# Regrouping a gated decay update and splitting its layer-norm moments in halves, ahead of a routed FFN

## The edit

The decay layer no longer writes normed rows. `decayed` is scaled by the gate's tanh when ScalarE copies it from PSUM. The mean is subtracted and the product with `decayed` is taken in one instruction for each block, which needs no root; the root enters in the update, `sq * rstd + x`, again one instruction for each block. The moments and roots of both norms, and F3's rows, go in halves: both halves' moments, both halves' products, then the update of half 0 and its new moments, the same for half 1, then the rows of half 0 and of half 1. Three semaphore counts are renumbered.

```diff
-L3 = Ffn("l3x", 22, None, 20, 18, None, None)
-F3 = Ffn("f3", 24, 22, 21, 19, None, 4)
+L3 = Ffn("l3x", None, None, 20, 18, None, None)
+F3 = Ffn("f3", 22, 22, 22, 20, None, 4)
...
-            def inverse_root(m, n):
+            def inverse_root(m, first, n):
+                cut = slice(first, first + n)
                 pool.wait_ge(moments_ready, m + 1)
-                pool.tensor_tensor(rstd[:, 0:n], ve[:, 0:n], neg_half[:, 0:n], ALU.pow).then_inc(rstd_ready, 1)
+                pool.tensor_tensor(rstd[:, cut], ve[:, cut], neg_half[:, cut], ALU.pow).then_inc(rstd_ready, 1)
...
-            inverse_root(L3.m0, NB)
-            inverse_root(F3.m0, NB)
+            for blk in (L3, F3):
+                for th in range(NH):
+                    inverse_root(blk.m0 + th, 4 * th, 4)
...
             def decayed_out():
                 for th in range(NH):
                     act.wait_ge(set_pe, PE_SET["decay"][th])
-                    act.activation(decayed[:, 4 * th:4 * th + 4, :], bank[2 + th][:, :].rearrange("p (b k) -> p b k", k=P), ACT.Copy).then_inc(set_act, 1)
+                    act.activation(decayed[:, 4 * th:4 * th + 4, :], bank[2 + th][:, :].rearrange("p (b k) -> p b k", k=P), ACT.Copy,
+                                   scale=tgs[:, 3:4]).then_inc(set_act, 1)
...
-                if blk is L3:
-                    for th in range(NH):
-                        cut = slice(4 * th, 4 * th + 4)
-                        dve.wait_ge(xn_ready, blk.a0 + th + 1)
-                        dve.tensor_tensor(sq[:, cut, :], xn[:, cut, :], decayed[:, cut, :], ALU.mult).then_inc(l3_mul, 1)
-                    for th in range(NH):
-                        cut = slice(4 * th, 4 * th + 4)
-                        dve.wait_ge(l3_mul, th + 1)
-                        dve.scalar_tensor_tensor(x[:, cut, :], sq[:, cut, :], tgs[:, 3:4], x[:, cut, :], ALU.mult, ALU.add).then_inc(l3_done, 1)
+            def last_moments(th, ready):
+                cut = slice(4 * th, 4 * th + 4)
+                dve.wait_ge(*ready)
+                for b in range(4 * th, 4 * th + 4):
+                    m = dve.bn_stats(st6[:, b, :], x[:, b, :])
+                link(m)
+                for b in range(4 * th, 4 * th + 4):
+                    m = dve.bn_aggr(mv[:, b, :], st6[:, b, :])
+                link(m)
+                dve.tensor_scalar(ve[:, cut], mv[:, cut, 1], EPS, None, ALU.add).then_inc(moments_ready, 1)
+
+            def decay_products(th):
+                for b in range(4 * th, 4 * th + 4):
+                    m = dve.scalar_tensor_tensor(sq[:, b, :], x[:, b, :], mv[:, b, 0:1], decayed[:, b, :], ALU.subtract, ALU.mult)
+                m.then_inc(l3_mul, 1)
+
+            def add_decayed(th):
+                dve.wait_ge(l3_mul, th + 1)
+                dve.wait_ge(rstd_ready, L3.m0 + th + 1)
+                for b in range(4 * th, 4 * th + 4):
+                    m = dve.scalar_tensor_tensor(x[:, b, :], sq[:, b, :], rstd[:, b:b + 1], x[:, b, :], ALU.mult, ALU.add)
+                m.then_inc(l3_done, 1)
+
+            def last_rows(th):
+                dve.wait_ge(rstd_ready, F3.m0 + th + 1)
+                for b in range(4 * th, 4 * th + 4):
+                    m = dve.tensor_scalar(x_row[:, b, :], x[:, b, :], mv[:, b, 0:1], rstd[:, b:b + 1], ALU.subtract, ALU.mult)
+                m.then_inc(xn_ready, 1)
+
+            def last_norms():
+                for th in range(NH):
+                    last_moments(th, (ffn_done, 7))
+                for th in range(NH):
+                    decay_products(th)
+                for th in range(NH):
+                    add_decayed(th)
+                    last_moments(th, (l3_done, th + 1))
+                for th in range(NH):
+                    last_rows(th)
...
             low_rank()
-            normed_inputs(L3)
-            normed_inputs(F3)
+            last_norms()
             route_f3()
             gated_mixture()
```

More of the change, by code:

```diff
@@ L593, in _ @@
             attention(SECOND, -1)
-            inverse_root(F1.m0, NB)
+            inverse_root(F1.m0, 0, NB)
             def gather(blk, j):
@@ L622, in _ @@
             attention(THIRD)
-            inverse_root(F2.m0, NB)
-            inverse_root(L3.m0, NB)
-            inverse_root(F3.m0, NB)
+            inverse_root(F2.m0, 0, NB)
+            for blk in (L3, F3):
+                for th in range(NH):
+                    inverse_root(blk.m0 + th, 4 * th, 4)
             pool.wait_ge(stored3, 16 * 2 * NH)
@@ L1641, in normed_inputs @@
             def normed_inputs(blk):
-                if blk is L3:
[L1644 to L1648, removed]
+                ready = [(resid_done, blk.r0 + b + 1) for b in range(NB)]
                 variance([(ready[b], x[:, b, :]) for b in range(NB)])
@@ L1652, in normed_inputs @@
                 dve.wait_ge(rstd_ready, blk.m0 + 1)
+                rows = x_row if blk is F1 else xn
                 for b in range(NB):
[L1654 to L1657, removed]
+                    m = dve.tensor_scalar(rows[:, b, :], x[:, b, :], mv[:, b, 0:1], rstd[:, b:b + 1], ALU.subtract, ALU.mult)
```

## The computation

```python
def _layernorm(x, axis=-1, eps=1e-05):
    m = jnp.mean(x, axis=axis, keepdims=True)
    v = jnp.var(x, axis=axis, keepdims=True)
    return (x - m) / jnp.sqrt(v + eps)
...
def _L3_xattn_ref(q, k, v):
    kv = jnp.swapaxes(k * v, 0, 1)
    def step(r, kv_t):
        r = DECAY * r + kv_t
        return (r, r)
    _, rs = jax.lax.scan(step, r0, kv)
    return q * jnp.swapaxes(rs, 0, 1)
...
x = x + jnp.tanh(g_ffn[2]) * _L2_ffn_ref(_layernorm(x, axis=-1), ...)
x = x + jnp.tanh(g_xattn[3]) * _L3_xattn_ref(_layernorm(x, axis=-1), ctx_1024, ctx_1024)
x = x + jnp.tanh(g_ffn[3]) * _L3_ffn_ref(_layernorm(x, axis=-1), ...)
```

## Baseline

| | us |
|---|---|
| median of 3 runs | 658.6 |
| lowest, highest | 656.32, 662.84 |
| the profiled execution | 661.38 |
| its span in the profile | 659.6 |
| VectorE busy | 359.6 (55%) |
| TensorE busy, matmul | 524.0 (79%) |
| GpSimd busy | 164.5 (25%) |

### One profiled run, no edit

How to read it: one execution, slowest core, us unless ns; L and a number is a source line. 1 busy time by engine, 2 the same in 40 slices (tenths; PEclk the granted TensorE clock), 3 DMA queues, 4 the chain that set the end, 5 groups by cost and what they waited for, 6 DMA issues and landing times. The chain is left out here.

```text
span 659.6 us, 12624 instructions
## 1 busy us (share of the span) xinstructions
PE 524.0 (79%) x4432; PEld 375.7 (57%) x4432; DVE 359.6 (55%) x1041; ACT 254.8 (39%) x514; POOL 164.5 (25%) x202
## 2 busy tenths in 40 slices
PE   3898999998899899979984688389995713399991
PEld 2566666665666555746643577156653213299991
DVE  4556686766455378776655211356554174466532
ACT  2255665545345632346551132135553501122331
POOL 3104261526221010010000474200000000355641
PEclk9999999989899999999995599679998575599996
DMA  8334222122122000123302476122220002499963
GB/s 239 69 84 110 61 53 67 43 56 61 30 55 62 6 1 0 27 67 77 74 17 64 156 237 200 41 52 61 58 58 1 0 0 65 150 329 306 301 189 107
DMA packets 69377, 59.91 MB, mean 91 GB/s; under 512 B 8674, under 2 KB 59620, under 8 KB 69316
## 3 DMA queue, kind: packets, MB, share of 16 engines
q1 hardware_dynamic: 65124, 52.93, 28.6%
q0 software_dynamic: 2432, 4.99, 2.8%
q10 hardware_dynamic: 1760, 1.19, 0.6%
HBM read 35.62 MB, written 4.59 MB: 61 GB/s over the span
## 5 line engine op out<-in xcount | busy, mean ns | idle before, releaser
L1260 ACT ACTIVATE probs<-bank 128x512 f32<-128x512 f32 x160 | 95.5, 597 | 104.4 <-PE bank L802 103.2
L1518 DVE TENSOR_REDUCE neg_max<-bank 128x4 f32<-128x512 f32 x160 | 107.3, 687 | 24.2 <-PE bank L783 22.5
L783 PE MATMUL bank<-k_blk,q_st 128*128 128x512 f32 x160 | 86.1, 543 | 5.8 <-issue 2.6
L800 PE MATMUL bank<-q_blk,k_st 128*128 128x512 f32 x160 | 81.8, 511 | 0.8 <-DVE max_t L1524 0.6
L802 PE MATMUL bank<-max_t,selm 128*128 128x128 bf16 x640 | 65.1, 225 | 0.0
L812 PE MATMUL bank<-probs,v_pad 128*32 128x128 f32 x1280 | 59.4, 282 | 4.3 <-ACT probs L1260 4.2
L802 PEld LDWEIGHTS bank<-max_t,selm 128*128 128x128 bf16 x640 | 37.2, 100 | 38.5 <-issue 37.6
L736 PE MATMUL bank<-qk_hi,sel 128*128 128x256 f32 x144 | 43.6, 326 | 12.8 <-POOL qk_lo L521 4.9
L601 POOL DMA_INDIRECT x_slot<-table,gather_of x38 | 36.8, 969 | 54.1 <-issue 30.0
L812 PEld LDWEIGHTS bank<-probs,v_pad 128*32 128x32 f32 x1280 | 27.6, 108 | 28.6 <-ACT probs L1260 14.6
L535 POOL COPY v_pad<-v_st 128x128 f32<-128x128 f32 x32 | 11.4, 357 | 127.6 <-PE bank L812 116.4
(11 more groups left out here) (322 smaller groups left out, 1063.9 us busy)
## 6 DMA issues: line engine op xcount, KB each, us to landing
q_blk<-q_st SPq DMA_DIRECT2D x160, 64.0 KB, 2.1
k_blk<-k_st SPq DMA_DIRECT2D x128, 64.0 KB, 2.0
w_all<-in_w SPq DMA_DIRECT2D x16, 512.0 KB, 4.5
hid<-in_w SPq DMA_DIRECT2D x15, 512.0 KB, 5.0
w_all<-in_w SPq DMA_DIRECT2D x8, 256.0 KB
hid<-in_w SPq DMA_DIRECT2D x8, 256.0 KB, 4.5
ctx_t<-in_w SPq DMA_DIRECT2D x4, 512.0 KB
table<-x_row SPq DMA_DIRECT2D x6, 256.0 KB, 2.6
```

The costliest lines, as they stand in the source:

```text
L783: pe.matmul(dst[:, :], q_st[:, q.e, g, :], k_blk[:, q.e, g, :], start=not mask, stop=True, skip_group_check=True).then_inc(s_ready, 1)
L800: pe.matmul(dst[:, :], k_st[:, q.u.k % 2, q.e, g, :], q_blk[:, q.e, g, :], start=not mask, stop=False, skip_group_check=True)
L1260: act.activation(probs[:, g, :], SHIFT[g % 2][:, :], ACT.Exp, scale=q.u.layer.scale).then_inc(exp_done, 1)
L1518: dve.tensor_reduce(neg_max[:, q.e, QUAD * g:QUAD * (g + 1)], SCORE[g % 2][:, :].rearrange("p (h k) -> p h k", h=QUAD), AX_X, ALU.max, neg ...
```

## Timing with the edit

Run time stayed within half a per cent, down by 0.45%.

With the change the kernel takes 656.25 us (median of 20 runs, 652.2 to 659.61); before it is 659.37 us in as many runs beside it. The ratio of the runs is 0.9955, with a 95% interval of 0.9935 to 0.9976: about 3.0 us less, between 1.6 and 4.3 (the two medians differ by 3.1). The profiled span is 654.5 us instead of 659.6, but only part of that difference belongs to the change, as the following rows show.

A forecast was written before the change was run, and what follows sets the result against it. VectorE, with GpSimd's roots between, was taken to bound the 15.27 us stretch. The new order ends the rows at 545.3 instead of 548.2, 2.9 us earlier: 658.6 - 2.9 = 655.7 us, range 651.8 to 660.0.

The forecast's parts named there:

- Hidden roots: Decay layer and last FFN norm: the decay layer's two roots run beside the products, which end at 538.0 us.
- Fewer instructions: Decay layer on VectorE: eight products and eight updates of 128x128 take 4.3 us instead of 4.8 for rows and broad operations.
- Halves: Moments of both norms: cutting adds fixed cost; four columns take 1.45 us up to the root's start, eight take 2.60.
- Both idle waits gone: VectorE's two 1.75 us waits for eight-column roots vanish; the last root ends near 544.2 us, as rows 0 do.
- The rest moves forward whole: Behind the last rows: transposes, router, token map, gathers, expert tiles and output are unchanged and move forward by 2.9 us.
- The scale in the earlier copy: ScalarE's earlier copy: the scale that goes into it costs no new instruction.
- Contention as the way to slower: Four roots beside VectorE, both stretched by memory contention: at 1 us each, 4 us go back, giving 659.7 us.

## Review

### Why the prediction was right, and which of its terms were off

The prediction was 655.7 us, within 1% of before; 656.25 was measured, and a gain of 3.0 us (1.6 to 4.3) where 2.9 was forecast. It started from 658.6 us, the median of three runs; twenty gave 659.37. The main cause of the gain is that VectorE no longer stands still for GpSimd's roots. Before, it waited twice for a root of eight columns, 1.75 us each, 3.50 us in all; with the change 0.22 us of waiting is left. The rest of the stretch, work and the short gaps in it, did not get less: 15.27 - 3.50 = 11.77 us before, 12.38 - 0.22 = 12.16 us after. So 3.28 us of waiting went, 0.39 us of work and gaps came, and the stretch from the first statistics to the last FFN's rows is 2.89 us shorter.

- *Hidden roots.* The prediction let the decay layer's roots run beside moments and products, and the FFN's first beside the other half's update. The trace shows that. With the same instructions, but VectorE waiting for each root at once, four idle times of 1.12 us appeared, the stretch was 17.02 us and the kernel took 661.32 us, no less than before: the regrouped instructions without the overlap are worth nothing.
- *Fewer instructions: over-estimated.* Taking away the normed rows and the broad product and update for eight products and eight updates of one block each was to save 0.5 us (4.3 instead of 4.8). It saved 0.14: from 4.59 to 4.45 us, start to start. The 4.8 adds up 2.14, 1.28 and 1.41 us, durations of instructions that overlap at their ends; start to start they took 4.59. These 0.24 us of the miss did not enter the forecast, which was counted from the measured end of the stretch before. The prediction had taken 2.15 us for eight updates; in two batches with a moment between, they took 1.17 + 1.18. The pieces of one block cost the same per piece as the rows that went (eight in 2.19 us against 2.14), while two broad products had cost 1.28 us.
- *Halves: slightly over-priced.* Moments of four blocks were to take 1.45 us, start to start; they took 1.39 to 1.40. Four halves thus cost 5.57 us of VectorE, two whole ones, to the end of the small add that closes them, 2 x 2.52 = 5.04. This miss, 0.23 us too dear in four halves, offset the products and updates above (4.45 us where 4.3 was foreseen) and the last wait below (0.22 us where none was). So the mechanism was right, but that the stretch ended up within 0.01 us of its forecast (12.38 against 545.3 - 532.93 = 12.37) is luck.
- *Both idle waits gone: nearly.* The last root was foreseen to end just when the rows of half 0 do. It ended some 0.2 us later than needed, and the eight rows took 2.36 us instead of 2.14.
- *The rest moves forward whole.* From the end of the rows to the end of the span the six profiled kernels took 110.86 to 111.89 us, while the stretch ran from 12.38 to 30.18. With 64 more products in the stretch, 14.91 us longer than before, the time rose by 2.49% (1.94 to 3.04), where 2.26% means one to one.
- *The scale in the earlier copy.* It added no instruction, as foretold, but each of the two ScalarE copies took 0.69 us instead of 0.60. They lie some 190 us ahead of the stretch; whether their 0.18 us reach the end, no run tells, since the start of the stretch varies by 4 us between executions.
- *Contention as the way to slower.* Root and VectorE side by side were feared to hold each other up. Roots of four columns took 1.01 us alone and 1.01 to 1.05 beside VectorE in the changed kernel; eight products took 2.19 us either way.

The two parts of the change overlap in what they remove. The regrouped update alone, with moments and roots of all eight columns at once, shortens the stretch by 2.02 us; the halves alone, with rows, product and update of the decay layer as before, by 2.30; both by 2.89, not 4.32. Either hides the wait for the decay layer's root, and it can be hidden only once. The halves are what hides the FFN's root: with the regrouped update alone VectorE still idles 1.81 us ahead of the FFN's rows.

### What to carry to other kernels

Where one engine hands a small reduction to another and waits for the answer, look in the timeline for that bracket of idle time and put work between the hand-over and the first use: algebra that moves the answer to the last step (subtract and multiply first, scale at the end) or a second half of the same work. Count the pieces: here the halves and the one-block instructions cost 0.39 us to hide 3.28. Price two such moves against the same list of waits before adding them up, since they may remove the same one.

### What the runs showed of the hardware

One root took longer beside VectorE. With moments, roots and rows in halves, but the decay layer's rows, product and update as before, a root of four columns that began at 539.75, 0.17 us after the start of a VectorE update of 128x512 with two tensors in SBUF, the on-chip memory, took 1.44 us instead of 1.01. Beside updates of 128x128 it took 1.05, and a root of eight columns beside eight products took 1.64 us, as it does alone. In no trace of the stretch did VectorE take longer beside a root: the update of 128x512 took 0.74 us beside the long root and 0.75 without one. The Trainium skill, "SBUF — State Buffer", section "Who interferes with whom", says that a VectorE instruction with two SBUF inputs contends with a GpSimd instruction that reads SBUF; its section "SBUF: two separate sides" says that whichever of the two starts first has the shared port pair for its whole instruction while the other fully blocks. The 1.44 us root agrees with the first of these; the eight products in 2.19 us with a root of 1.04 us among them, and in the same 2.19 us without one, do not agree with a block for the whole length of a root, and the measurement decides. The long root is one record of one execution, so that the update held it up is likely but not shown.

The start of the stretch, behind more than 500 us of work whose instructions are the same but for the scale in one copy, lay between 530.59 and 534.52 us in the six profiled executions. That spread is larger than the gain, so spans of two single executions would not have told it; the stretch by itself, cut out of each trace, came within 0.4 us of its forecast length in all five changed kernels. Four of these lengths were forecast with the trace of the change at hand.
